# The third stage of a three-stage kernel: one schedule of steps through all time blocks, with experts 48 steps behind

## What was changed

The steps of all four blocks stand in one loop of ticks. What stood between two blocks' steps now stands at fixed ticks among them: the normalisation of block i - 1 and its routing at ticks 1 to 49 of block i, the projections, gates and tables of block i + 1 at ticks 66 to 102. The tables `mul`, `add`, `z` (and `xTs`, `wt`, `accs`) get two buffers, and the work around the experts shares banks 6 and 7. The experts of a block start at tick 48 of the next block and run on, 8 ticks to a unit, through the block boundaries. The sigmoids become tanh of half the argument, with half the sum made on GpSimd (`whole_z`) and VectorE (`tables`). The table load for the exponential and the one back stay (`exps`); the one for the sigmoid is gone.

```diff
+        mul, add = sb("mul", [P, 2, ROWS, B, 3]), sb("add", [P, 2, ROWS, B, 3])
+        link, z = sb("link", [P, ROWS, B, 3]), sb("z", [P, 2, ROWS, B])
...
+        DELAY = 48
+        TICKS = NB * P + DELAY + P + 3 * SPU
+
+        def unit(s, behind):
+
+            q = s - P - DELAY - SPU * behind
+            j, m, c = q // P, q % P // SPU, q % SPU
+            return (j, m, c) if 0 <= j < NB else (None, None, None)
+
+        def bank(n, first, rest):
+            return first if n == 0 else rest
...
+            def whole_z(n, h):
+                rows = z[:, n % 2, 0:P, 4 * h:4 * h + 4]
+                pool.wait_ge(zc_sb, GB * n + h + 1)
+                pool.tensor_scalar(rows, rows, 0.5, 0.5, ALU.mult, ALU.add).then_inc(zh_sb, 1)
...
-            def time_block(i, first=False, last=False):
-                if not first:
-                    products(i - 1)
-                turn_states(i)
-                if not first:
-                    down(i - 1, UNITS - 2)
-                    down(i - 1, UNITS - 1)
-                if not last:
-                    project(i + 1)
...
+            for s in range(TICKS):
+                i, t = s // P, s % P
+                j, m, c = unit(s, 0)
+                if c == 0:
+                    up(j, m)
+                j, m, c = unit(s, 1)
+                if c == 4:
+                    down(j, m)
+                if 1 <= i <= NB:
+                    if t == 0:
+                        turn_states(i - 1)
+                    if t == 27:
+                        turn_tokens(i - 1)
+                    if t == 32:
+                        logits(i - 1)
+                    if t == 51:
+                        turn_weights(i - 1)
+                    if t == 55:
+                        biases(i - 1)
+                if i + 1 < NB:
+                    if t in (66, 70):
+                        turn_x(i + 1, t == 70)
+                    if t in (74, 86):
+                        project_z(i + 1, t == 86)
+                    if t in (78, 90):
+                        project_r(i + 1, t == 90)
+                    if t in (82, 94):
+                        project_c(i + 1, t == 94)
...
+            def gate_z(n, h):
+                act.wait_ge(z_ps, GB * n + h + 1)
+                act.wait_ge(zs_sb, max(0, (n - 1) * (P + 1)))
+                act.activation(z[:, n % 2, 0:P, 4 * h:4 * h + 4].rearrange("p t b -> p b t"),
+                               ps[:, bank(n, 2 + 3 * h, T_N + h), :].rearrange("p (b t) -> p b t", b=4), ACT.Tanh,
+                               bias=bz_half[:, :], scale=0.5).then_inc(z_sb, 1)
+
+            def gate_r(n, h):
+                act.wait_ge(r_ps, GB * n + h + 1)
+                act.wait_ge(linked, max(0, (n - 1) * (P + 1)))
+                act.activation(mul[:, n % 2, 0:P, 4 * h:4 * h + 4, A_].rearrange("p t b -> p b t"),
+                               ps[:, bank(n, 3 + 3 * h, T_N + 1 - h), :].rearrange("p (b t) -> p b t", b=4), ACT.Tanh,
+                               bias=br_half[:, :], scale=0.5).then_inc(r_sb, 1)
...
             def exps(i):
+                act.preload_act_table_set("exp_and_others")
                 act.wait_ge(lshift, i + 1)
                 act.activation(flat(ex[:, :, :]), flat(lgt[:, :, :]), ACT.Exp).then_inc(expd, 1)
+                act.preload_act_table_set("gelu_and_others")
...
-            def time_block(i, first=False, last=False):
-                steps(i, first, last)
-                act.preload_act_table_set("sigmoid_and_others")
-                square(2 * i)
-                if not last:
-                    copy_x(i + 1)
-                    gates(i + 1, 0)
-                square(2 * i + 1)
-                if not last:
-                    gates(i + 1, 1)
-                copy_xs(i)
-                if not first:
-                    r_square(i - 1)
-                act.preload_act_table_set("natural_log_exp_and_others")
-                exps(i)
-                act.preload_act_table_set("gelu_and_others")
-
-            for k in range(2 * GB):
...
+            for s in range(TICKS):
+                i, t = s // P, s % P
+                if i < NB:
+                    step(i, t)
+                j, m, c = unit(s, 0)
+                if c is not None and c % 2:
+                    gelu(j, m, c // 2)
+                if i + 1 < NB and t < 64 and t % 16 == 4:
+                    p_square(i + 1, t // 16)
+                if 1 <= i <= NB:
+                    if t in (3, 17):
+                        square(2 * (i - 1) + (t > 3))
+                    if t in (30, 31):
+                        copy_tokens(i - 1, t - 30)
+                    if t == 38:
+                        exps(i - 1)
+                    if t == 53:
+                        copy_weights(i - 1)
+                    if t == 58:
+                        copy_biases(i - 1)
+                if 2 <= i <= NB and t == 70:
+                    r_square(i - 2)
+                if i + 1 < NB:
+                    if t in (68, 72):
+                        copy_x(i + 1, t == 72)
+                    if t in (76, 88):
+                        gate_z(i + 1, t == 88)
+                    if t in (80, 92):
+                        gate_r(i + 1, t == 92)
+                    if t in (84, 96):
+                        candidate(i + 1, t == 96)
...
+            def tables(n, h):
+                rows = slice(4 * h, 4 * h + 4)
+                dve.wait_ge(z_sb, GB * n + h + 1)
+                dve.tensor_scalar(mul[:, n % 2, 1:P + 1, rows, S_], z[:, n % 2, 0:P, rows], -0.5, 0.5, ALU.mult, ALU.add)\
+                    .then_inc(zc_sb, 1)
+                dve.wait_ge(r_sb, GB * n + h + 1)
+                part = mul[:, n % 2, 0:P, rows, A_]
+                dve.tensor_scalar(part, part, u_half[:, :], u_half[:, :], ALU.mult, ALU.add).then_inc(ur_sb, 1)
+
+            def carry(n):
+                state, q = link[:, P, :, S_], n % 2
+                dve.wait_ge(linked, n * (P + 1))
                 dve.wait_ge(ur_sb, GB * (n + 1))
+                dve.wait_ge(zh_sb, GB * (n + 1))
                 dve.wait_ge(c_sb, GB * (n + 1))
+                dve.tensor_tensor(link[:, 0, :, S_], mul[:, q, 0, :, A_], state, ALU.mult).then_inc(a_part, 1)
+                dve.tensor_tensor(add[:, q, 1, :, S_], z[:, q, 0, :], state, ALU.mult).then_inc(zs_sb, 1)
+                dve.wait_ge(a_part, n + 1)
+                dve.tensor_tensor(link[:, 0, :, A_], link[:, 0, :, S_], add[:, q, 0, :, A_], ALU.add).then_inc(linked, 1)
...
-            def time_block(i, first=False, last=False):
-                steps(i, first, last)
-                norm_states(i, first)
-                route(i, first, last)
...
+            for s in range(TICKS):
+                i, t = s // P, s % P
+                if i < NB:
+                    if t == 0:
+                        carry(i)
+                    step(i, t)
+                j, m, c = unit(s, 2)
+                if c is not None and c % 2:
+                    weigh(j, m, c // 2)
+                if i + 1 < NB and t < 64:
+                    part, at = t // 16, t % 16
+                    if at == 2:
+                        p_centre(i + 1, part)
+                    if at == 6:
+                        p_variance(i + 1, part)
+                    if at == 10:
+                        p_scale(i + 1, part)
+                    if at == 12 and part % 2 == 0:
+                        p_add(i + 1, part // 2)
+                if 1 <= i <= NB:
+                    if t == 1:
+                        centre_states(i - 1)
+                    if t in (7, 20):
+                        variance(2 * (i - 1) + (t > 7))
+                    if t in (13, 25):
+                        scale_states(2 * (i - 1) + (t > 13))
+                    if t == 14:
+                        add_states(i - 1)
+                    if t == 15:
+                        centre_tokens(i - 1)
+                    if t == 34:
+                        logit_bias(i - 1)
+                    if t == 35:
+                        logit_max(i - 1)
+                    if t == 36:
+                        logit_shift(i - 1)
+                    if 40 <= t < 40 + ROUTING:
+                        routing(i - 1, t - 40)
+                if 2 <= i <= NB:
+                    if t == 66:
+                        r_centre(i - 2)
+                    if t == 74:
+                        r_variance(i - 2)
+                    if t == 82:
+                        r_scale(i - 2)
+                if i + 1 < NB and t in (98, 102):
+                    tables(i + 1, t == 102)
...
```

More of the change, by code:

```diff
@@ new lines, in _ @@
+            for part in range(2 * GB):
+                p_rsqrt(0, part)
+            for h in range(GB):
+                whole_z(0, h)
+            for s in range(TICKS):
+                i, t = s // P, s % P
+                if i + 1 < NB and t < 64 and t % 16 == 6:
+                    p_rsqrt(i + 1, t // 16)
+                if 1 <= i <= NB and t in (8, 21):
```

(151 more changed lines are left out.)

295 lines of the change are left out of this document (113 added, 182 removed).

## The program it belongs to

```python
def _L1_attn_ref(x, u, W, b, gamma, beta):
    ...
    proj = jnp.einsum('btd,ed->bte', xn, W) + b
    cand, g_z, g_r = jnp.split(proj, 3, axis=-1)
    z = jax.nn.sigmoid(g_z)
    r = jax.nn.sigmoid(g_r)
    def step(s, inp):
        c_t, z_t, r_t = inp
        h_tilde = jnp.tanh(c_t + r_t * (u * s))
        s_new = z_t * s + (1.0 - z_t) * h_tilde
        return (s_new, s_new)
    ...
def _L1_ffn_ref(x, Wg, bg, W1, b1, W2, b2):          # 8 experts, the best 2 of each token count
    ...
    scores = jax.nn.softmax(xt @ Wg + bg, axis=-1)
    topk_probs, topk_idx = jax.lax.top_k(scores, K)
    h = jnp.einsum('nd,edh->enh', xt, W1) + b1[:, None, :]
    h = jax.nn.gelu(h, approximate=False)
    eo = jnp.einsum('enh,ehd->end', h, W2) + b2[:, None, :]
    ...
x = x + _layernorm(_L1_attn_ref(_layernorm(x, axis=-1), ...), axis=-1)
x = x + _layernorm(_L1_ffn_ref(_layernorm(x, axis=-1), ...), axis=-1)
```

## The kernel as it stood

| quantity | value |
|---|---|
| median of 3 runs | 1811.21 us |
| profiled execution, its own time | 1811.8 us |
| its span | 1810.0 us |
| TensorE (PE) busy | 1503.5 us, 83% of the span |
| VectorE (DVE) busy | 1178.7 us, 65% |
| ScalarE (ACT) busy | 1040.6 us, 57% |
| GpSimd (POOL) busy | 576.7 us, 32% |
| first block's steps | 1147 to 1222 us of the span |
| experts | about 1249 to 1794 us of the span |

### Profiler output for the unedited kernel

The page is one execution under the profiler, slowest core; times in us unless marked ns, Lnnn a source line. Parts: engine busy times, 40 slices in busy tenths (PEclk is TensorE's granted clock), DMA queues, the critical chain, the costliest instruction groups (busy, mean ns, idle before and its releaser), DMA issues. The chain is left out here.

```text
span 1810.0 us, 35811 instructions
## 1 busy us (share of the span) xinstructions
PE 1503.5 (83%) x12721; PEld 1037.6 (57%) x12785; DVE 1178.7 (65%) x2829; ACT 1040.6 (57%) x2356; POOL 576.7 (32%) x599
## 2 busy tenths in 40 slices
PE   5888848999998898999999794207997998997996
PEld 3666625666666455666666452104774775675674
DVE  3677736888887465888888564676767756656312
ACT  3666627888877335888788332435555555553432
POOL 4676755545544124455455122001001101000000
PEclk9899969999999999999999997557998998998998
DMA  2000020000000000000000003000000000000000
GB/s 57 2 2 2 2 59 1 2 2 2 2 2 2 27 1 14 2 2 2 2 2 2 1 1 100 1 0 1 1 1 13 1 1 1 13 1 1 12 1 12
DMA packets 20317, 15.85 MB, mean 9 GB/s; under 512 B 5850, under 2 KB 17452, under 8 KB 20140
## 3 DMA queue, kind: packets, MB, share of 16 engines
q1 hardware_dynamic: 20140, 13.55, 2.6%
HBM read 11.45 MB, written 2.10 MB: 7 GB/s over the span
## 5 line engine op out<-in xcount | busy, mean ns | idle before, releaser
L609 POOL TENSOR_TENSOR lt_t_sin<-lt_raw,lt_rot 128x512 f32<-128x512 f32 x128 | 160.2, 1274 | 302.7 <-ACT lt_raw L821 290.6
L1257 PEld LDWEIGHTS ps<-re_w,re_hid 128*128 128x128 f32 x2048 | 238.4, 193 | 27.9 <-issue 16.9
L1383 ACT ACTIVATE re_hid<-ps,re_b 128x512 f32<-128x512 f32 x256 | 173.4, 677 | 136.0 <-PE ps L1245 135.7
L1245 PE MATMUL ps<-re_xTs,re_w 128*128 128x512 f32 x512 | 243.4, 619 | 7.1 <-ACT re_hid L1383 7.1
L1257 PE MATMUL ps<-re_w,re_hid 128*128 128x128 f32 x2048 | 239.7, 276 | 0.6 <-DVE re_accs L1536 0.6
L1391 ACT ACTIVATE re_add<-re_link 128x8 f32<-128x8 f32 x512 | 108.7, 212 | 119.1 <-DVE re_link L1553 116.0
L1553 DVE TENSOR_TENSOR_SCAN re_link<-re_mul,re_add 128x24 f32<-128x24 f32 x512 | 105.5, 206 | 94.6 <-ACT re_add L1391 69.3
L1536 DVE SCALAR_TENSOR_TENSOR re_accs<-ps,re_wt,re_accs 128x128 f32<-128x128 f32 x256 | 82.9, 345 | 124.1 <-PE ps L1257 112.9
L1245 PEld LDWEIGHTS ps<-re_xTs,re_w 128*128 128x128 f32 x512 | 96.2, 199 | 109.7 <-issue 94.5
L618 POOL TENSOR_TENSOR lt_t_cos<-lt_t_cos,lt_t_sin 128x1024 f32<-128x1024 f32 x64 | 151.7, 2370 | 9.2
L849 ACT ACTIVATE lt_prob<-lt_prob 128x512 f32<-128x512 f32 x128 | 80.6, 630 | 100.8 <-DVE lt_prob L981 100.8
(11 more groups left out here) (234 smaller groups left out, 3319.9 us busy)
## 6 DMA issues: line engine op xcount, KB each, us to landing
re_w<-L_ffn_W_dram SPq DMA_DIRECT2D x1, 2048.0 KB, 9.3
out_dram<-X SPq DMA_DIRECT2D x4, 512.0 KB, 3.2
X<-L_attn_x_dram SPq DMA_DIRECT2D x3, 512.0 KB
lt_wqkv<-L_ffn_wqkv_dram SPq DMA_DIRECT2D x2, 768.0 KB, 5.1
lt_w<-L_ffn_w_dram SPq DMA_DIRECT2D x2, 341.0 KB
lt_rot_base<-const_rot_dram SPq DMA_DIRECT2D x1, 512.0 KB, 4.2
lt_wo<-L_ffn_wo_dram SPq DMA_DIRECT2D x2, 256.0 KB, 5.1
X<-L_attn_x_dram SPq DMA_DIRECT2D x1, 384.0 KB, 5.5
```

The costliest lines, as they stand in the source:

```text
L609: pool.tensor_tensor(t[:, :, :, to], u[:, :, :, frm], r[:, :, to].unsqueeze(2).to_broadcast([P, 2, LH, half]), ALU.mult)\
L1245: pe.matmul(ps[:, T_U + c, :], w1[:, m % E, P * c:P * c + P], xTs[:, 4 * P * (m // E):4 * P * (m // E) + 4 * P], start=True, stop=True)\
L1257: mm = pe.matmul(ps[:, T_D + m % 2, P * t:P * t + P], hid[:, m % 2, c, P * t:P * t + P], w2[:, m % E, c, :], start=(c == 0), stop=(c == HC ...
L1383: act.activation(hid[:, m % 2, c, :], ps[:, T_U + c, :], ACT.Gelu, bias=b1[:, m % E, c:c + 1])\
```

## Timing with the edit

The kernel needs nearly the same time, 0.44% less.

The kernel after takes 1804.31 us (median of 5 runs, 1802.65 to 1805.77) against 1811.21 us: a ratio of 0.9956, 95% interval 0.9939 to 0.9972. Its profiled execution took 1802.93 us, its span is 1801.1 us.

The account below looks back on a forecast made before the run. The prediction took TensorE to bound the stage once experts run; expert stretch -60, later start +40, TensorE waits +13 and prologue -5 summed to -12 us, giving 1799 us, range 1773 to 1829.

Parts of the forecast that it names:

- The gain in the expert stretch: Third stage, 64 expert units: with block boundaries moved under the steps, the stretch shrinks by about 60 us before new waits.
- 13 us of new waits: Expert stretch: VectorE and ScalarE do not quite keep up in a block's crowded first half; TensorE waits 13 us in all.
- The late start: Before the first expert: gates, tables, normalisation, logits and routing inserted among steps make it start about 40 us later.
- such work lands at 0.8 of its length: Steps before the experts: work inserted among them lengthens the chain by some 0.8 of its own length.
- the 30 us of it before the first unit: The 48 steps (25 us) before the first expert: inserted normalisation, logits and routing add some 30 us, about 55 us together.
- The prologue's 5 us: Prologue: halves projected as they are ready and one table load less gain about 5 us.
- The strongest way to the other side: Inserted VectorE and ScalarE work delays GELUs 10 us a block beyond allowance, ending near 1825 us; slower overall had chance 0.28.

## Looking back

### Why the prediction was right, and which of its terms were not

**The main cause.** The change makes the expert units follow each other more closely and makes them start later; the stage keeps the difference, 9.2 of 699.7 us (of the kernel's time, 6.9 us between the medians). The normalisation of a block's states and tokens, a chain of waits between VectorE, ScalarE and GpSimd, used to stand between two blocks' steps, and TensorE, which sets the time once experts run, waited for it. Now the experts' units flow on while it runs. From the second unit's first product to the last one, TensorE's waits for the normalised tokens fell from 23.8 to 3.3 us (who waited for whom, us in all, times, longest; before, then after):

```profile
PE ps L1294 <- DVE re_yn L1477: 23.8, 3, 11.8
```

```profile
PE ps L1293 <- DVE re_yn L1503: 3.3, 2, 1.8
```

The same stretch as a whole (length, then busy time and instructions of TensorE, its weight loads, VectorE, ScalarE and GpSimd, granted clock, DMA; before, then after):

```profile
1253.00:1794.00 541.00, 502.78 (x2784) 361.44 (x2783) 306.93 (x1153) 273.34 (x694) 34.13 (x37) 0.96 0.01 4
```

```profile
1287.00:1785.00 498.00, 485.02 (x2760) 348.87 (x2759) 265.52 (x1016) 255.22 (x629) 32.34 (x33) 0.99 0.01 4
```

TensorE's idle time fell from 38 to 13 us and its busy time by 18. About 3 of the 18 us are one block's weights and biases, which now fall ahead of the second unit; the rest is the same products in less time, at a mean granted clock of 0.99 instead of 0.96. That the clock is higher because the idle times are shorter fits the boundaries (0.97 to 1.00 against 0.88 and 0.79) but was not tried by itself.

With units counted through all blocks, 16 to a block, the kernel takes 133.1 us from unit 17 to 33 instead of 144.7, and 119.6 from 33 to 49 instead of 140.8, where 16 units alone need 16 x 7.01 = 112.2. With that chain alone put back ahead of a block's first step, and all else as changed, the third stage took 65.8 us more (756.3 against 690.5 us), and TensorE idled 17.60 us at a boundary. That shows that the chain must not hold the units; it does not size the gain, since the kernel before waited only 6.0, 6.0 and 11.8 us at its boundaries, with other products to do meanwhile. The gates, projections and tables, which the change moves too, were not put back by themselves, so their share is not shown.

**The gain in the expert stretch** was forecast as 60 us less 13 us of new waits, 47. Counted from the first unit, as the forecast counted it, the stretch fell by 25.4 us only, from 545.9 to 520.5; from the second unit on it fell by 42.6, from 540.9 to 498.3. The term that was too small is the 13 us of waits: from the first unit on TensorE was idle for 23.9 us. Behind the second unit it was 12.8, as allowed; the other 11.0 lie between the first two units, where the forecast had none (8.76 us for the routing's weights and 2.28 for their copy on ScalarE). The first two units' products up also took 5.58 and 6.43 us instead of 3.44, at a granted clock near 0.55, which the forecast left out. Two edits show what crowding cost: at a block boundary the first scan waited 5.82 us for the turning of the states, which stood behind a product up in TensorE's queue, and with the turning put first the stage took 7.0 us less; and with the next block's normalisation moved out of the crowded first half it took 6.0 us less, of which 5.5 came before the second unit. Both with an earlier prologue took 13.6 us off.

**The late start** was forecast as 40 us, less 5 in the prologue. The first unit starts 16.2 us later. Inserted work delayed the steps less than I reckoned (block 1 ends 5.9 us later, not 12; that such work lands at 0.8 of its length, and the 30 us of it before the first unit, stand on no row shown). From the end of block 1's steps to the first unit it took 36.1 us, not 55: the forecast let 48 steps pass before the first unit, whose products up need only the turned tokens: with the experts 40 steps behind instead of 48 the first unit started at 153.5 us of the stage instead of 153.8. The second unit then comes 22.2 us after the first, where before the change it was 5.0: its products need the first unit's GELUs, the first of which stands at step 49 on ScalarE and ended at 1278.26 us of the span, and in TensorE's queue they stand behind the turning of the routing's weights and the biases, until 1286.6 us. With the experts 40 steps behind, so that the GELUs come earlier and two units stand ahead of the weights, the second unit came 6.7 us after the first and the stage took 8.1 us less; with the weights merely earlier and 48 steps, 2.1 us. Which of the two did more stays open.

**The prologue's 5 us** did not come: the first scan is 0.5 us earlier. The two halves did not overlap, since ScalarE's first copy stood behind all four squares and waited for halved constants that VectorE made last. With both moved up, the first scan came 4.6 us earlier and the stage took 3.4 us less.

**The strongest way to the other side** was that crowded steps hold GELUs back by 10 us a block more than allowed. It did not happen: from the second unit on TensorE waited 7.0 us for GELUs in all, against 7.1 before the change.

**A low clock before the experts** was a rival after the result. Keeping TensorE busy through that time with added products raised the granted clock from 0.50, the 1.2 GHz level, to 0.86, and the stage took 691.6 us against 690.5. The second unit's products up then took 3.60 us instead of 6.43, but the added products also put off the first unit by 10.1 us, so what the low clock alone costs is not shown.

The direction and the time were right in part by luck: the start came out 19 us better than forecast (+16.2 against +35), the expert stretch 22 us worse (-25.4 against -47), and the two errors cancel. Counted from the second unit the terms lie nearer, +33.4 and -42.6, but only because the 17 us that were added between the first two units, which the forecast did not have, make up for a start that it put too late.

The Trainium skill says on the page "Perfetto Trace Analysis" (section "Tensor Engine Instruction (MATMUL, LD_WEIGHTS)") that the execution queues of VectorE, ScalarE and GpSimd are strictly first in, first out, and that TensorE's can pull weight loads ahead of running products. The wait of 5.82 us agrees: the turning of the states, whose last input was ready at 1356.5 us, began at 1361.96, behind a product up that had begun at 1358.53. The waits of 8.76 and 17.60 us are of another kind: there TensorE stood before work that was not ready, with little or nothing ready behind it.

### What to carry to other kernels

When a serial chain is spread under another engine's work, go through every engine's queue in program order at each place where the streams meet, and ask what stands behind an instruction that waits, or behind a long one: two such places, the turning of the states behind a product up and the prologue's copy behind squares and constants, cost 7.0 and 3.4 us here, where the whole change brought 9.2. Put work that others wait for ahead of a long product that is in no hurry. Where a product must wait, let more than one unit be ready ahead of it, with what those units need from other engines in time: that and earlier weights brought 8.1 us. With the turning first, the earlier prologue, the later normalisation and a denser schedule with two units ahead of the weights the kernel took 0.9812 of the time before (0.9778 to 0.9846), where the change alone took 0.9956.

### What the runs showed that I had not expected

The gate r costs ScalarE more where it now goes: from the same 512 columns it took 663 ns into a contiguous tile before and 1525 ns into the table, whose elements stand 24 floats apart; the gate z, 8 floats apart, took 1195 ns as a sigmoid and 1182 ns as a tanh, so it is not the change of function. The candidate, 24 floats apart in both kernels, took 1546 and 1532 ns. The multiplication of r by u on VectorE fell in return from 847 to 634 ns.

The experts' time does not follow their delay in step: 16 ticks more cost 5.4 us, 8 ticks fewer gained 8.1 us, 2.1 of which came with the earlier weights and biases alone.
